# A two-layer graph network on one core: another order of work at the front and at the layer ends, and products with zeros in TensorE's last waits

**Profiler page.** How to read it: one execution, slowest core, us unless ns; L and a number is a source line. 1 busy time by engine, 2 the same in 40 slices (tenths; PEclk the granted TensorE clock), 3 DMA queues, 4 the chain that set the end, 5 groups by cost and what they waited for, 6 DMA issues and landing times.

```text
span 4004.2 us, 116734 instructions
## 1 busy us (share of the span) xinstructions
PE 3628.9 (91%) x24044; PEld 2998.4 (75%) x24044; DVE 3234.6 (81%) x10935; ACT 687.8 (17%) x1422; POOL 2989.1 (75%) x3152
## 2 busy tenths in 40 slices
PE   7999999998999999899879999999899989989998
PEld 6777777777777777777657777777787778777776
DVE  5888888888888888888867788787788788778887
ACT  1021212212121221212211111111111111111111
POOL 7777777777777777777757777777777777777776
PEclk8999999999999999999989999899899999999999
DMA  4333333333333333333323333333333333333332
GB/s 135 81 86 87 86 87 86 88 87 86 86 86 89 84 88 87 86 86 87 88 59 79 80 79 80 80 80 80 79 80 80 80 79 80 80 79 81 80 80 67
DMA packets 474938, 334.48 MB, mean 84 GB/s; under 512 B 294887, under 2 KB 418150, under 8 KB 474258
## 3 DMA queue, kind: packets, MB, share of 16 engines
q0 software_dynamic: 150608, 256.47, 24.3%
q1 hardware_dynamic: 308690, 66.47, 8.4%
q10 hardware_dynamic: 14960, 5.62, 0.6%
HBM read 312.18 MB, written 16.06 MB: 82 GB/s over the span
## 4 chain that ended last, share of the span: by engine, by line
PE 27%; issue 22%; POOL 20%; DVE 12%; DMA 7%; SPq 7%; DVEq 4%; ACTq 2%; ACT 0%; POOLq 0%
POOL rows L642 19%; PE bank L1369 7%; PE bank L1334 5%; DMA rows<-table,src 5%; PE bank L1371 5%; SPq L511 4%; PE w_pair L1352 4%; PE w_pair L1348 3%; DVE sh_vec L980 2%; DVEq L1060 2%; DVE sh_dot L985 2%; DVE hot L974 2%; DMA src<-in_src 2%; SPq L391 1%; ACTq L818 1%
## 5 line engine op out<-in xcount | busy, mean ns | idle before, releaser
L642 POOL DMA_INDIRECT rows<-table,src x3124 | 2954.8, 946 | 995.9 <-issue 895.4
L1369 PE MATMUL bank<-hot,prod 128*128 128x96 f32 x6448 | 1397.4, 299 | 280.8 <-DVE acc L1054 267.7
L1369 PEld LDWEIGHTS bank<-hot,prod 128*128 128x128 f32 x6448 | 1040.1, 199 | 435.0 <-DVE acc L1054 321.4
L1371 PE MATMUL bank<-hot,prod 128*128 128x48 f32 x6448 | 1154.0, 262 | 0.0
L1371 PEld LDWEIGHTS bank<-hot,prod 128*128 128x128 f32 x6448 | 1021.3, 200 | 0.0
L716 ACT ACTIVATE hidden<-bank 128x256 f32<-128x256 f32 (+1 forms) x806 | 395.6, 491 | 2954.3 <-PE bank L1334 1174.2
L1334 PE MATMUL bank<-attr,fc1w 128*128 128x256 f32 (+1 forms) x1612 | 765.8, 559 | 21.0 <-ACT hidden L716 15.7
L1348 PEld LDWEIGHTS w_pair<-fc2w,hidden 100*128 100x128 f32 x3224 | 583.7, 201 | 225.3 <-issue 225.3
L980 DVE TENSOR_TENSOR sh_vec<-rows,bank 128x384 f32<-128x384 f32 x806 | 445.3, 552 | 349.9 <-DMA rows<-table,src 318.7
L1348 PE MATMUL w_pair<-fc2w,hidden 100*128 100x192 f32 x3224 | 623.2, 338 | 0.0
L1352 PE MATMUL w_pair<-fc2w,hidden 128*128 128x384 f32 x1612 | 620.0, 509 | 0.0
(11 more groups left out here) (126 smaller groups left out, 1730.2 us busy)
## 6 DMA issues: line engine op xcount, KB each, us to landing
rows<-table ACTq DMA_DIRECT2D x6800, 0.6 KB
rows<-table SPq DMA_DIRECT2D x6000, 0.6 KB
rows<-table,src POOLq DMA_INDIRECT x3124
attr<-in_attr SPq DMA_DIRECT2D x201, 64.0 KB
attr<-in_attr SPq DMA_DIRECT2D x201, 40.0 KB
sph<-in_sph SPq DMA_DIRECT2D x98, 64.0 KB
x_in_t<-in_xt SPq DMA_DIRECT2D x49, 96.0 KB, 2.5
x_in<-in_x SPq DMA_DIRECT2D x49, 80.0 KB, 3.8
```

What stands on the lines that cost most here:

```text
L642: return nc.gpsimd.indirect_dma_start(out=rows[:, slot, t, :], out_offset=None, in_=d[f"table{l}"][0:NT * P, :], in_offset=bass.IndirectOf ...
L1369: mm(ps[:, 0:AB_COLS], p[:, 0:C_AT], o[:, 0:SPH, :].rearrange("p b w -> p (b w)"), start=(t == 0), stop=last, skip_group_check=True)
L1371: done = mm(ps[:, AB_COLS:COUNT_COLS], p[:, C_AT:PROD], o[:, 0:SPH + 1:SPH, :], start=False, stop=last, skip_group_check=True)
```

**Starting point.**

- time, median of 3 (lowest to highest): 4005.48 us (4004.46 to 4008.65)
- profiled execution, its own time: 4006.03 us
- its span: 4004.2 us
- TensorE busy: 3628.9 us (91%)
- VectorE busy: 3234.6 us (81%)
- GpSimd busy: 2989.1 us (75%)
- mean granted TensorE clock: 0.943
- chain that ended last, largest line: GpSimd's gathers, 19%

**Reference program.**

```python
h = silu(edge_scalars @ Wfc1)            # per edge; constant factors left out
w0, w1, w2, w3 = split(h @ Wfc2)         # 64, 64, 32, 32
f0, f1 = x0 @ Wl1_0 * a, einsum(x1, Wl1_1) * a      # per node: the table
e0, e1 = f0[edge_src], f1[edge_src]                 # gathered per edge
mid0, mid1 = w0 * e0 * sh0, w3 * einsum('eum,em->eu', e1, sh1)
mid2, mid3 = w1 * e0 * sh1, w2 * e1 * sh0
scal, vec = smean(mid0, mid1), smean(mid2, mid3)    # segment sums by edge_dst, over the count
conv = concat(scal @ Wl2_s, vec @ Wl2_v) * a
out = sc + (scal @ Wa) * a * conv                   # sc: x by its own weights
x = layernorm(x + out)                              # input of layer 1
```

**Modification.** The front: GpSimd clears the accumulator after it has issued its loads instead of before; VectorE evicts its whole share of the table before it scales weights; TensorE enters the loop when the weights have landed, and waits for the scaled ones only at the first node tile.

The layer ends: each piece of work on the two last tiles has a step number of its own (AFTER holds the numbers of the other tiles, unchanged; LAST those of the two). The product of a tile with its own weights is a piece of its own, ahead of the sums' product, and the second tile's sums are multiplied before the first tile is transposed. VectorE adds the sums of the third-last chunk before the products of the last, those of the second-last right behind them, and spreads the last chunk's one-hot matrix before its rows are waited for.

The zeros: behind the last sums of a layer TensorE multiplies zeros into a bank that nobody reads, three times in both layers, and in layer 0 again four times behind the first tile's tables and once behind the second tile's transpose.

```diff
 WARM = 2
+BUSY = (3, 0, 0, 4, 1)
...
-    base += [max(base[-1] + 6, C - 5), max(base[-1] + 11, C)]
-    assert head + ROUND * n_rounds <= base[NT - 2] + 4
-    LOAD, STAGE, CONV, BASE, GATE, MIX, STATS, ROOT, NORM = 4, 4, 5, 5, 6, 7, 8, 9, 9
-    TRANS, COPY, MAPS, OUT, RESID, CLEAR = 10, 11, 11, 12, 12, 13
-    STORE = (18, 15)
+    AFTER = {"load": 4, "stage": 4, "self": 5, "conv": 5, "base": 5, "gate": 6, "mix": 7, "stats": 8, "root": 9, "norm": 9, "trans": 10,
+             "copy": 11, "maps": 11, "out": 12, "resid": 12, "clear": 13, "store0": 18, "store1": 15}
+    end = max(C, base[-1] + 11)
+    LAST = ({"load": end - 4, "stage": end - 1, "self": end, "conv": end, "base": end, "gate": end + 1, "mix": end + 2,
+             "stats": end + 3, "root": end + 3, "norm": end + 4, "trans": end + 3, "copy": end + 4, "maps": end + 4, "out": end + 5,
+             "resid": end + 10, "clear": end + 5, "store0": end + 9, "store1": end + 9},
+            {"load": end - 1, "stage": end + 2, "self": end + 1, "conv": end + 2, "base": end + 5, "gate": end + 6, "mix": end + 7,
+             "stats": end + 8, "root": end + 6, "norm": end + 9, "trans": end + 5, "copy": end + 7, "maps": end + 6, "out": end + 8,
+             "resid": end + 11, "clear": end + 8, "store0": end + 10, "store1": end + 10})
+    last_step = end + 11
+    assert head + ROUND * n_rounds <= min(end - 4, C)
...
-        def over_steps(eng, step, last):
+        def over_steps(eng, step):
             def at_step(s):
-                def tile(off):
+                def tile(piece):
                     for n in range(NT):
-                        if base[n] + off == s:
+                        if (base[n] + AFTER[piece] if n < NT - 2 else LAST[n - (NT - 2)][piece]) == s:
                             return n
...
-            nc.gpsimd.memset(acc[:, :, :], 0.0).then_inc(acc_zeroed, 1)
...
                 pool.dma_start(*sph_load(b * BODY, BODY, b)).then_inc(early_sph_in[b], 16)
+            nc.gpsimd.memset(acc[:, :, :], 0.0).then_inc(acc_zeroed, 1)
...
-            table_pairs(1)
+            table_pairs(len(mine))
+            dve.wait_ge(pair_act, pairs_by(1, n_quads))
+            for h in range(2):
+                own(nc.vector.tensor_copy(iota_ps[h], iota[:, :]))
             dve.wait_ge(weights_in, 16 * len(act_loads))
             dve.wait_ge(more_weights_in, 16 * len(pool_loads))
             third = 1.0 / math.sqrt(VEC)
             scale_nodew(0, 1)
             scale_nodew(1, 0)
             own(scale_nodew(1, 1))
-            table_pairs(1)
             own(nc.vector.tensor_scalar(ident[:, :], row_i[:, :], 0.0, None, ALU.is_equal))
             for l in range(2):
                 own(nc.vector.tensor_scalar(convw[l][:, :, :], convw[l][:, :, :], conv_scale[l], None, ALU.mult))
@@ -940,14 +952,9 @@
                 for m in (1, 2):
                     nc.vector.tensor_copy(convyz[l][MUL0:P, m - 1, m * MUL1:(m + 1) * MUL1],
                                           convw[l][MUL0:P, 1, MUL0:MUL0 + MUL1])
-                table_pairs(1)
             nc.vector.tensor_copy(convyz[0][0:MUL0, 0, yz_cols[0] - 1:yz_cols[0]], ident[0:MUL0, 0:1])
             nc.vector.tensor_scalar(convw[0][96:128, 0, ALPHA:ALPHA + 1], convw[0][96:128, 0, ALPHA:ALPHA + 1],
                                     third, None, ALU.mult).then_inc(weights_ready, 1)
-            table_pairs(len(mine))
-            dve.wait_ge(pair_act, pairs_by(1, n_quads))
-            for h in range(2):
-                own(nc.vector.tensor_copy(iota_ps[h], iota[:, :]))
...
+            def spread(g, h):
+                dve.wait_ge(sph_copied, g + 1)
+                dve.wait_ge(hot_made, g + 1)
+                spread_hot(h, sph_ps[h]).then_inc(hot_ready, 1)
             def spreads(l, c, k):
                 g, h, slot = chunk_no(l, c), half(l, k), slot_of(l, c, k)
+                last = isinstance(c, int) and c == C - 1
+                if last:
+                    spread(g, h)
                 dve.wait_ge(rows_in[slot], rows_landed(l, c, k))
                 if far_chunk(c, k):
                     b = slot - RING
@@ -1012,8 +1027,8 @@
                     dve.sem_inc(turn["dve"])
                 dve.wait_ge(sph_copied, g + 1)
                 sh_times(h, slot, sph_ps[h]).then_inc(vec_made, 1)
-                dve.wait_ge(hot_made, g + 1)
-                spread_hot(h, sph_ps[h]).then_inc(hot_ready, 1)
+                if not last:
+                    spread(g, h)
                 dve.wait_ge(vec_made, g + 1)
                 sh_sum(h).then_inc(dot_made, 1)
...
-                    if in_range(c - 3, C):
+                    if in_range(c - 3, C) and not (isinstance(c, int) and C <= c < C + 2):
                         add_sums(l, c - 3, k - 3)
+                    if isinstance(c, int) and c == C:
+                        add_sums(l, C - 2, (C - 2) % ROUND)
...
+                    if isinstance(c, int) and c == C - 1:
+                        add_sums(l, C - 3, (C - 3) % ROUND)
                     if in_range(c, C):
                         spreads(l, c, k)
                         products(l, c, k)
...
-            for _ in range(WARM):
-                mm(bank[7][:, :], zeros[:, :], zeros[:, :].unsqueeze(1).broadcast_to([P, 4, P]), start=True, stop=True)
+            def busy(ps, n):
+                for _ in range(n):
+                    mm(ps, zeros[:, :], zeros[:, :].unsqueeze(1).broadcast_to([P, 4, P]), start=True, stop=True)
+            busy(bank[7][:, :], WARM)
...
-            pe.wait_ge(weights_ready, 1)
+            pe.wait_ge(weights_in, 16 * len(act_loads))
+            pe.wait_ge(more_weights_in, 16 * len(pool_loads))
...
-            def conv(l, n):
-                b, number = buf(n), tile_no(l, n)
+            def node_bank(l, n):
+                b = buf(n)
                 if b:
                     pe.wait_ge(hidden_ready, (l + 1) * C)
                 elif reached(last_user(l, n), 1):
                     pe.wait_ge(maps_ready if l == 0 else mixed_ready, last_user(l, n))
-                if l == 0:
-                    pe.wait_ge(node_in[b], node_loads(0, n))
-                    self_mm(b)
+            def self_part(n):
+                b = buf(n)
+                if isinstance(n, int) and n == 0:
+                    pe.wait_ge(weights_ready, 1)
+                node_bank(0, n)
+                pe.wait_ge(node_in[b], node_loads(0, n))
+                self_mm(b)
+            def conv(l, n):
+                b, number = buf(n), tile_no(l, n)
+                if l == 1:
+                    node_bank(1, n)
                 pe.wait_ge(sums_staged, number + 1)
                 conv_mm(l, b).then_inc(conv_done, 1)
...
-                    if l == 0 and tile(TRANS) is not None:
-                        transpose(tile(TRANS))
-                    if l == 0 and tile(MAPS) is not None:
-                        node_maps(tile(MAPS))
-                    if tile(CONV) is not None:
-                        conv(l, tile(CONV))
+                    if l == 0 and tile("trans") is not None:
+                        transpose(tile("trans"))
+                    if l == 0 and tile("maps") is not None:
+                        node_maps(tile("maps"))
+                    if l == 0 and tile("self") is not None:
+                        self_part(tile("self"))
+                    if tile("conv") is not None:
+                        conv(l, tile("conv"))
                     if in_range(c - 2, C):
                         sum_edges(l, c - 2, k - 2)
-                over_steps(pe, step, base[NT - 1] + (MAPS if l == 0 else CONV))
+                    if isinstance(c, int) and end + 1 <= c <= end + 5 and (l == 0 or c == end + 1):
+                        busy(bank[2][:, :], BUSY[c - end - 1])
+                over_steps(pe, step)
```

More of the change, by code:

```diff
@@ L343, in over_steps, with tile @@
                     for k in range(ROUND):
-                        def tile(off, k=k):
-                            if (k - off) % BODY:
+                        def tile(piece, k=k):
+                            if (k - AFTER[piece]) % BODY:
                                 return None
-                            return i * (ROUND // BODY) + ((head + k - off) // BODY - BEHIND)
+                            return i * (ROUND // BODY) + ((head + k - AFTER[piece]) // BODY - BEHIND)
                         step(i * ROUND + (head + k), k, tile)
-            for s in range(head + ROUND * n_rounds, last + 1):
+            for s in range(head + ROUND * n_rounds, last_step + 1):
                 step(s, s % ROUND, at_step(s))
@@ L564, in step @@
                         load_group(l, c, k)
-                    if tile(LOAD) is not None:
-                        if l == 1 and isinstance(c, int) and tile(LOAD) == 0:
+                    if tile("load") is not None:
+                        if l == 1 and isinstance(c, int) and tile("load") == 0:
                             sp.wait_ge(res_stored[0], 16 * (NT - 1))
```

(50 more changed lines are left out.)

**Effect.** Change in run time: +0.22%.

The changed kernel takes 4015.2 us (median of 8, 4012.37 to 4023.14), the kernel before beside it 4007.2 us: ratio 1.0022, 95% interval 1.0014 to 1.0031. It is slower by 8 us, where 13.7 us less were forecast.

What follows compares the result with a forecast made beforehand. The prediction took GpSimd's gathers to set the pace between the ends, so front, turn and tail savings count one for one: 8.5 + 4.5 + 0.7 = 13.7 us, from 4005.5 to 3991.8 us, range 3987 to 3997.

Steps and rivals of the forecast that it cites:

- The front: Start of the kernel up to the first gather: loads first and table ahead of scaling bring that gather 8.5 us earlier.
- the wait for weights and the low clock behind it: At the front: TensorE's 5.42 us stand and some 3 us of lower clock on six tiles go, 8.5 us together.
- a clear which ends before the table is stored delays nothing: At the front: the moved clear should end near 38 us, before the table is stored, leaving the 8.5 us whole.
- The turn: Between layer 0 and layer 1: overlapping tile chains save some 6 us, zeros cost 1 to 2 us; net 4.5 us.
- The overlap of the two late tiles: At the turn: the second tile's weights multiplied ahead of the first's transpose make the chains overlap, some 6 us less.
- the four zeros: At the turn: 3.4 us at the higher clock, holding the second transpose up 1 to 2 us.
- the prediction's other side: Zeros at the lower clock add some 7 us at the turn, 2 at the tail; front halved: about 4002 us.
- The tail: End of the kernel: last sum starts about 1 us earlier, three zeros may eat part; 0.7 us less.
- That only the ends count: Whole kernel: GpSimd's gathers set the pace unchanged, so only savings at front, turn and tail count, one for one.

**Why the prediction was wrong.**

**The main cause.** The change moved GpSimd's clear of the accumulator from 1 us to 17.27 us, where it runs until 38.34 us, and VectorE's three casts from int32 to float32 (24 numbers of a window, then the edge indices), which follow the fifth eviction of the table, came at 22.42 us, under it. The first of them, which takes 0.18 us by itself, was held on VectorE until 38.37 us. The evictions behind it stood still, TensorE stopped for 12.92 us and then multiplied at the lower of its two clock levels, 1.2 GHz (granted clock 0.50 from 35 to 42 us; 0.77 us for a pair that takes 0.38), and the first gather slid from 49.99 to 58.00 us. Those 8.0 us account for the measured loss of 8.0 us. That the two agree so closely is chance, since other stretches moved by a few us as well (below); but over the seven changed kernels that ran, whose first gathers start between 6.6 us earlier and 13.8 us later than before, the time moved with that start to within 2.3 us. With the casts moved behind the table, and the clear left late, the first gather started at 44.65 us and the kernel took 0.9988 of the time before; with the clear put first again it started at 43.38 us and the kernel took 0.9991. With the old front and the new layer ends it took 1.0003, the same as before.

The Trainium skill, "SBUF — State Buffer", section "SBUF: two separate sides", says that VectorE and GpSimd share one pair of ports, that of a GpSimd instruction and a VectorE instruction which needs the pair the one that starts first holds it for its whole instruction, and that the other is blocked, not slowed. The trace agrees that a cast is blocked and ends 0.03 us after the clear. It differs in two places, by the recorded times: with the clear cut into four instructions one behind the other, the cast still ended 0.03 us after the last of them; and with the casts moved ahead of the clear, a cast that started 1.6 us before it was held nonetheless. No run here shows the port itself; the runs show who is held, and until when. The two-operand evictions from PSUM are not held (0.55 us under the clear).

**The front, forecast 8.5 us less, came out 8.0 us more.** The sum took away the wait for weights and the low clock behind it, and placed the end of the moved clear rightly (near 38 us, 38.34 measured). The step that failed is the one after it: that a clear which ends before the table is stored delays nothing. The sum asked only who waits for the clear by a semaphore. Who runs beside it was not asked; before the change the casts came at 22.74 us, just behind the clear, so the kernel before never showed the two together. The other part of the step was right but too large: without the collision the first gather starts 5.3 to 6.6 us earlier than before, not 8.5.

**The turn, forecast 4.5 us less, came out level.** From the end of layer 0's last sums to layer 1's first gather it took 18.32 us before and 18.66 us after. Two terms were mis-sized. The overlap of the two late tiles was put at 6 us; with the zeros left out the turn took 16.16 us, so it is worth 2.2 us in these profiles. The second tile's chain on VectorE still starts only when the first tile is normalised (first tile 2026.73 to 2027.09 us, the second tile's first step at 2027.01), and the first tile's normalising waits for the last sums in both orders. The first tile even lost 0.8 us (5.63 us from the last sums to its transpose, 4.87 us before), 0.5 us of it because ScalarE now clears another tile's sums (0.62 us) right ahead of loading the function table for the first tile's square root.

And the four zeros were taken at 3.4 us by the higher clock, 2.4 GHz. In the changed kernel's profile they took 6.09 us at a granted clock of 0.59 and held the second tile's transpose up by 3.6 us instead of 1 to 2. The same zeros fared otherwise elsewhere: in three more kernels they took 4.8 to 5.2 us and the turn was 17.3 us; in two more, with the casts moved ahead of the clear or behind the table, they took 3.60 us at a granted clock of 1.00, held the transpose up by 1.2 us as the prediction has it, and the turn was 15.6 us. So even with the zeros as assumed the turn gave 2.7 us and not 4.5. Against a turn without zeros they gave back 0.6 us or cost 1.1 to 2.5 us; the prediction's other side had put the lower clock at 7 us. What decides the level there was not tried and stays open.

**The tail, forecast 0.7 us less, was 1.2 us longer** (19.6 to 20.8 us from the start of the last gather). The earlier additions did bring the last sums forward, until they waited for their products (they start 0.15 us behind them, 0.67 us before); but three zeros stood between the last sums and the last tile's weights and took 4.70 us, and TensorE came to the staged sums 2.55 us late. The products behind the zeros then ran at a granted clock of 1.00, which gave part of it back: from the staged sums to VectorE's mixing it was 3.9 us, and 2.5 us before and without zeros.

**That only the ends count** held for layer 0: its gathers took 1952.3 to 1952.4 us in the kernel before and in four kernels with parts of the change (1955.3 us in the changed kernel's own profile; 1957.2 and 1957.4 us in two kernels on a slower chip). In layer 1 it missed a price: the first 142 gathers took 180.4 us before and 181.3 to 184.9 us in all seven kernels with the changed ends, because gathers waited for products in the first chunks (3.1 and 2.9 us with the old front and the new ends, 2.25 us before). The zeros are not its cause, since it is there without them (183.0 us). What sets it was not tried and stays open; one profile of the kernel before is a narrow base for it. It eats what the turn gives: with the old front the new ends changed the time by a ratio of 1.0003 (0.9993 to 1.0012).

**What to carry to other kernels.**

When a long GpSimd instruction is moved, list every VectorE instruction that will run beside it, not only those that wait for it: a conversion of 24 numbers was held for 16 us here, while evictions from PSUM ran on untouched. An instruction whose recorded time is many times its usual one, ending with another engine's, is the sign of it in a trace: the engine counts as busy, so it stands in the chain that ended last and not among that engine's waits. Zeros that are to keep TensorE's clock up must be priced at both of its levels (the same four took 3.6 us in two kernels and 4.8 to 6.1 us in four) and against the moment at which the next real product is ready.

**What the runs showed that was not expected.**

A cast that was on VectorE 1.6 us before the recorded start of the clear (15.67 against 17.26 us) was held until the clear's end nonetheless, while in the run with the clear put first the same casts took 0.18 and 0.36 us beside GpSimd's issues of DMAs. And four clears in a row held a cast as long as one clear of the same size (to 38.51 and 38.37 us): the change from one GpSimd instruction to the next, whose recorded spans overlap by 0.1 us, let nothing through. Whether the clear takes hold ahead of its recorded start, or the DMA issues in front of it do, was not tried.
